# Turned attention probabilities handed between engines in halves of 512 columns

## The diff under test

The turned tile is handed over in two halves of 512 columns. `prob_turn` signals after its first four transposes (`p_half`) and after the last four (`p_turned`); `prob_high` and `prob_low` run once for each half, each waiting for its half; `prob_turn` waits for half k of the low part of the unit before ahead of overwriting half k; `prob_use` waits for one half of the low part ahead of the three products that read it. The semaphores of the high and low part count two for a unit, and the later waits for their last value are doubled.

```diff
--- before.py
+++ after.py
@@ -137,7 +137,7 @@
         srow_ok = sem("srow_ok"); hT_raw = sem("hT_raw"); key_hi_ok = sem("key_hi_ok"); keyT_done = sem("keyT_done")
         q_raw = sem("q_raw"); q_hi_ok = sem("q_hi_ok"); q_split = sem("q_split")
         sco_raw = sem("sco_raw"); sco_out = sem("sco_out"); max_ok = sem("max_ok"); exp_ok = sem("exp_ok")
-        p_turned = sem("p_turned"); pT_hi_ok = sem("pT_hi_ok"); pT_lo_ok = sem("pT_lo_ok")
+        p_half = sem("p_half"); p_turned = sem("p_turned"); pT_hi_ok = sem("pT_hi_ok"); pT_lo_ok = sem("pT_lo_ok")
         pv_done = sem("pv_done"); o_out = sem("o_out"); att_raw = sem("att_raw"); att_ok = sem("att_ok")
         edge_in = sem("edge_in"); edge_ok = sem("edge_ok"); coef_ok = sem("coef_ok")
         adj_loaded = [sem(f"adj_loaded{i}") for i in range(2)]
@@ -457,8 +457,11 @@
                 nc.vector.transpose(dst, src).then_inc(adj_turned, 1)
 
             def prob_low(w):
-                dve.wait_ge(pT_hi_ok, w + 1)
-                nc.vector.tensor_tensor(pT_lo, pT_ps[:, :], pT_hi.bitcast(f32), ALU.subtract).then_inc(pT_lo_ok, 1)
+                for k in range(2):
+                    dve.wait_ge(pT_hi_ok, 2 * w + k + 1)
+                    cols = slice(512 * k, 512 * k + 512)
+                    nc.vector.tensor_tensor(pT_lo[:, cols], pT_ps[:, cols], pT_hi[:, cols].bitcast(f32), ALU.subtract)\
+                      .then_inc(pT_lo_ok, 1)
 
             def coef_first(c):
 
@@ -679,8 +682,13 @@
                 nc.scalar.activation(a_hi[n % 2], turned[n % NT], ACT.Copy).then_inc(hi_ok, 1)
 
             def prob_high(w):
-                act.wait_ge(p_turned, w + 1)
-                nc.scalar.activation(pT_hi, pT_ps[:, :], ACT.Copy).then_inc(pT_hi_ok, 1)
+                for k in range(2):
+                    if k == 0:
+                        act.wait_ge(p_half, w + 1)
+                    else:
+                        act.wait_ge(p_turned, w + 1)
+                    cols = slice(512 * k, 512 * k + 512)
+                    nc.scalar.activation(pT_hi[:, cols], pT_ps[:, cols], ACT.Copy).then_inc(pT_hi_ok, 1)
 
             def exp_piece(b, j, i):
                 c, g = b // 2, b % 2
@@ -878,21 +886,22 @@
                 b, v = w // GB, w % GB
                 i = v // 4
                 pe.wait_ge(exp_ok, GB * b + 7 + i)
-                wait(pe, pT_lo_ok, w)
                 for k in range(2):
+
+                    wait(pe, pT_lo_ok, 2 * w - 1 + k)
                     col = P * (2 * (v % 4) + k)
                     for j in range(CT):
                         last = tr(pT_ps[:, 512 * k + P * j:512 * k + P * (j + 1)],
                                   slot[slot_of[b][j][i]][:, col:col + P], ident[:, :])
-                last.then_inc(p_turned, 1)
+                    last.then_inc(p_half if k == 0 else p_turned, 1)
 
             def prob_use(w):
                 b, v = w // GB, w % GB
                 g = b % 2
-                pe.wait_ge(pT_lo_ok, w + 1)
                 if v == 0:
                     wait(pe, o_out, b)
                 for k in range(2):
+                    pe.wait_ge(pT_lo_ok, 2 * w + k + 1)
                     t = HT * g + 2 * v + k
                     hi, lo = pT_hi[:, 512 * k:512 * (k + 1)], pT_lo[:, 512 * k:512 * (k + 1)]
                     mm(pv_ps, stat_hi[:, t, :], hi, start=v == 0 and k == 0, stop=False)
@@ -949,7 +958,7 @@
 
 
             free_after = {("y", 4): (sco_out, ONE), ("y", 5): (sco_out, ONE), ("y", 6): (acc_out, 8),
-                          ("y", 7): (pT_lo_ok, ONE), ("y", 0): (pT_lo_ok, ONE), ("y", 1): (o_out, 16),
+                          ("y", 7): (pT_lo_ok, 2 * ONE), ("y", 0): (pT_lo_ok, 2 * ONE), ("y", 1): (o_out, 16),
                           ("y", 2): (acc_out, 13), ("y", 3): (acc_out, 14), ("z", 0): (acc_out, 9),
                           ("z", 1): (acc_out, 10), ("z", 2): (acc_out, 11), ("z", 3): (acc_out, 12),
                           ("z", 4): (acc_out, 15), ("z", 5): (acc_out, 16), ("z", 6): (acc_out, 17),
```

## What the kernel has to compute

```python
def _layernorm(x, axis=-1, eps=1e-05):
    m = jnp.mean(x, axis=axis, keepdims=True)
    v = jnp.var(x, axis=axis, keepdims=True)
    return (x - m) / jnp.sqrt(v + eps)
...
    def _L0_gnn_ref(H, adj, W_l, W_r, W_h, W_g, gamma):
...
        H_l = H @ W_l
        H_r = H @ W_r
        S = H_l @ H_r.T
        beta = jax.nn.softmax(S, axis=-1)
        B = beta @ H
        O = B @ W_h @ W_g
        return adj @ H + gamma * O

    def _L1_gnn_ref(x, d_list, U, Vt, weight, filt, bias):
...
        xw = x @ weight
        Vxw = Vt @ xw
        scale = jnp.sum(d_list * filt * d_list, axis=0)
        out = U @ (scale[:, None] * Vxw)
        return out + bias
    h = jnp.maximum(_layernorm(x, axis=-1), 0.0)
    x = x + _L0_gnn_ref(h, adj, L0_gnn_W_l, L0_gnn_W_r, L0_gnn_W_h, L0_gnn_W_g, L0_gnn_gamma)
    h = jnp.maximum(_layernorm(x, axis=-1), 0.0)
    x = x + _L1_gnn_ref(h, L1_gnn_d_list, adj, adj, L1_gnn_weight, L1_gnn_filt, L1_gnn_bias)
    return x
```

## Baseline

| what | value |
|---|---|
| median of 3 runs | 1122.03 us (1121.11 to 1133.54) |
| profiled execution, its own time | 1134.83 us |
| span of the profiled execution | 1133.0 us |
| PE / DVE / ACT / POOL busy in the span | 94% / 75% / 63% / 29% |
| mean granted TensorE clock | 0.989 of full speed |

### Profiler output for the unedited kernel

How to read it: one execution, slowest core, us unless ns; L and a number is a source line. 1 busy time by engine, 2 the same in 40 slices (tenths; PEclk the granted TensorE clock), 3 DMA queues, 4 the chain that set the end, 5 groups by cost and what they waited for, 6 DMA issues and landing times.

```text
span 1133.0 us, 14523 instructions
## 1 busy us (share of the span) xinstructions
PE 1061.4 (94%) x5248; PEld 875.4 (77%) x5248; DVE 849.1 (75%) x1203; ACT 716.1 (63%) x905; POOL 323.9 (29%) x147
## 2 busy tenths in 40 slices
PE   3679999999999999999999999988999999999968
PEld 2468887887887887887887887766888888888756
DVE  4867878878878878778778778558886666688856
ACT  3666666566666666666666656547885555577745
POOL 1454444444444445444444444101000000000000
PEclk9989999999999999999999999999999999999989
DMA  9858877877877887886886797449998676699961
GB/s 206 233 163 217 211 198 202 207 211 197 214 211 194 218 221 183 216 225 182 209 229 186 200 236 263 166 162 427 430 384 313 251 286 245 229 367 405 377 252 38
DMA packets 120663, 270.93 MB, mean 239 GB/s; under 512 B 7952, under 2 KB 94736, under 8 KB 113168
## 3 DMA queue, kind: packets, MB, share of 16 engines
q1 hardware_dynamic: 113952, 267.41, 76.5%
q10 hardware_dynamic: 6640, 2.59, 1.0%
HBM read 195.00 MB, written 74.97 MB: 238 GB/s over the span
## 4 chain that ended last, share of the span: by engine, by line
PE 81%; DVE 10%; issue 3%; DMA 2%; ACT 2%; POOL 1%; ACTq 1%; SPq 0%; DVEq 0%; POOLq 0%
PE bank L874 13%; PE bank L885 9%; PE bank L898 5%; PE bank L980 5%; PE bank L982 5%; PE bank L981 5%; PE bank L900 5%; PE bank L899 5%; PE bank L985 5%; PE bank L987 4%; PE bank L913 4%; PE bank L986 4%; PE bank L915 4%; PE bank L914 4%; DVE probT L461 2%
## 5 line engine op out<-in xcount | busy, mean ns | idle before, releaser
L326 POOL TENSOR_TENSOR asplit<-turned,asplit 128x1024 fp32r<-128x1024 f32 x128 | 307.1, 2399 | 373.3 <-ACT asplit L679 373.3
L683 ACT ACTIVATE probT<-bank 128x1024 fp32r<-128x1024 f32 x128 | 131.5, 1027 | 252.7 <-PE bank L885 252.7
L437 DVE TENSOR_SCALAR_CACHE_REDUCE slots<-bank 128x1024 f32<-128x1024 f32 x128 | 156.5, 1222 | 85.8 <-PE bank L874 85.8
L461 DVE TENSOR_TENSOR probT<-bank,probT 128x1024 fp32r<-128x1024 f32 x128 | 156.3, 1221 | 78.6 <-ACT probT L683 77.2
L874 PE MATMUL bank<-keys,qsplit 128*128 128x512 f32 x768 | 202.3, 399 | 5.8 <-DVE keys L391 2.5
L874 PEld LDWEIGHTS bank<-keys,qsplit 128*128 128x128 f32 x768 | 143.3, 190 | 37.6 <-DVE slots L437 3.2
L457 DVE STREAM_TRANSPOSE turned<-adj_raw 128x1024 f32<-128x1024 f32 x128 | 158.9, 1242 | 0.3 <-issue 0.3
L692 ACT ACTIVATE slots<-slots,small 128x1024 f32<-128x1024 f32 x128 | 146.3, 1143 | 1.6 <-DVE small L444 1.5
L679 ACT ACTIVATE asplit<-turned 128x1024 fp32r<-128x1024 f32 x128 | 134.2, 1049 | 9.2 <-DVE turned L457 4.7
L885 PEld LDWEIGHTS bank<-ident,slots 128*128 128x128 f32 x1024 | 120.3, 141 | 17.1 <-issue 0.2
L885 PE MATMUL bank<-ident,slots 128*128 128x128 f32 x1024 | 133.4, 273 | 0.0
(11 more groups left out here) (153 smaller groups left out, 1784.1 us busy)
## 6 DMA issues: line engine op xcount, KB each, us to landing
slots<-adjT SPq DMA_DIRECT2D x33, 2048.0 KB, 10.1
adj_raw<-in_adj_dram SPq DMA_DIRECT2D x128, 512.0 KB, 8.4
adjT<-turned SPq DMA_DIRECT2D x128, 512.0 KB, 4.7
adj_raw<-adjT SPq DMA_DIRECT2D x23, 2048.0 KB, 9.9
xw_dram<-xw_new SPq DMA_DIRECT2D x14, 256.0 KB, 8.1
slots<-in_x_dram SPq DMA_DIRECT2D x8, 256.0 KB, 8.1
xb<-in_x_dram SPq DMA_DIRECT2D x32, 64.0 KB, 2.6
x_dram<-xb SPq DMA_DIRECT2D x8, 256.0 KB, 5.3
```

Source lines behind the costliest of these rows:

```text
L326: nc.gpsimd.tensor_tensor(a_lo[n % 2], turned[n % NT], a_hi[n % 2].bitcast(f32), ALU.subtract)\
L437: nc.vector.tensor_scalar(slot[slot_of[b][j][i]], sco_ps[:, :], -1.0, None, ALU.mult, ALU.min, accum_out=pmin[:, v:v + 1]).then_inc(sco_ou ...
L461: nc.vector.tensor_tensor(pT_lo, pT_ps[:, :], pT_hi.bitcast(f32), ALU.subtract).then_inc(pT_lo_ok, 1)
```

## On the chip

Run time went down by 1.5%.

| what | before | after |
|---|---|---|
| median of 4 runs | 1122.82 us | 1108.82 us (1101.09 to 1112.91) |
| ratio after / before | | 0.9849, 95% interval 0.9805 to 0.9893 |
| profiled execution, its own time | 1134.83 us | 1112.16 us |
| span of the profiled execution | 1133.0 us | 1110.4 us |
| PE / DVE / ACT / POOL busy in the span | 94 / 75 / 63 / 29% | 95 / 76 / 65 / 29% |

A forecast was written before the change was run, and what follows sets the result against it. The prediction took TensorE to bound the first stage, where the change acts. From 1122 us it took 10.5 us for stalls and the start and added 3 us for new waits: about 1114.5 us, range 1107 to 1123.

The forecast's parts named there:

- the price of the stalls: First stage, before the products with turned probabilities: 18 stalls of TensorE lose about 0.5 us each, 9 to 10 us.
- 1 to 2 us from the start: Start of the first stage: perhaps 1 to 2 us more won there, beside the 18 stalls.
- 12.3 us of TensorE's waits for the low part: First stage, 100 to 740 us: 18 waits before these products, longest 1.2 us, nearly all the change can win.
- TensorE bound the stage throughout: First stage: TensorE busy in nearly every slice at full clock, with the handover of the turned probabilities running beside it.
- The early signal brings rounding forward by some 0.4 us: Handover, ScalarE: rounding starts some 0.4 us earlier, half of the transposes' 1.03 us less the handover.
- Halves cost VectorE 0.08 us and ScalarE 0.14 us a cycle, off the path: Handover: two halves cost VectorE 1.31 us against 1.23 and ScalarE 1.17 against 1.03, without lengthening the path.
- the stall behind row work shrinks and stays: Cycles with VectorE late from row work: earlier rounding helps nothing, the stall shrinks only by one half, 0.58 us.
- 3 us for the waits inside transposes and products: One wait inside the eight transposes, one inside the products, 128 times each: 0 to 0.05 us a cycle, likeliest 3 us.
- the way to the slower side: Wait amid the transposes breaks their overlap of weight loads: 0.15 us a cycle, 19 us against 10 won, 1131 us.

## Afterwards

### Why the prediction was right in kind and too small in size

It forecast 7.5 us (1122 to 1114.5). The measured gain is 17 us by the ratio (12 to 22). From the first product with turned probabilities to the last one the traces show 19.2 us less: 9.0 while TensorE still has scores to do (633.2 to 624.2 us), and 10.2 in the drain behind the last scores, nine cycles long (45.2 to 35.0 us). The main cause of the outcome: the handover of the turned probabilities kept TensorE waiting, half of it in nine cycles of the drain. With the halves in those nine cycles alone the drain fell from 45.2 to 34.9 us; with the halves everywhere else and those nine whole, the stage with scores fell from 633.2 to 624.5 us.

The step that failed is the price of the stalls: 18 of them at about 0.5 us, with 1 to 2 us from the start, 10.5 us in all, where 19.2 us went. Thirteen of the 18 lie in the stage with scores. An estimate by the prediction's own price is 6.5 us for them and 1 to 2 for the start, and 9.0 were measured. The other five lie in the drain, 2.5 us by the same price, and 10.2 were measured. So the price was nearly right with scores and four times too small in the drain. The measured time lies inside the stated 1107 to 1123 us, near its lower end, because that range was wider than the whole forecast gain; that is no support for the sum.

- **That the 12.3 us of TensorE's waits for the low part are nearly all the change can win**: the place was right, the amount was not. These waits of PE fell from 16.8 to 1.8 us, and no other wait changed by as much; the time won was 19.2 us.
- **The size of the stalls, first reason: the window and the drain.** The prediction had TensorE bound the stage throughout. It took 12.3 us in 18 stalls from a window that ended at 740 us, added "1 to 2 us from the start of the stage", and gave each stall about 0.5 us. Four of the nine drain stalls lay outside the window, at the stage's end; the start has one of 0.6 us. And the 0.5 us came from cycles in which VectorE is late by its own row work. (The four normalisations of 0.59 us that the prediction counts there are a mean: one takes 1.06 to 1.42 us, beside a GpSimd operation, and three take 0.33.) In the drain nothing stands in front of the low part: transposes, a rounding of 1.03 us, a subtraction of 1.22 us and the products follow one another in a cycle of 4.9 us, of which TensorE has work for about 3.6. There every part of the handover that is shortened counts until TensorE's own work fills the cycle: the nine cycles lost 10.2 us, 1.13 us each, and after the change PE is busy in all of the 35.0 us.
- **Second reason: the idle time of PE instead of that of PEld.** In one drain cycle of the kernel before, at 730 us, PE is idle for 0.98 us and PEld for 1.42 us; the matmul in front is drawn as 0.39 us long, while the next one normally follows after 0.23 us. Over the span the two views of the same stalls in the kernel before are 16.8 us in 23 (PE) and 30.7 us in 38 (PEld):

```profile
PEld bank L898 <- DVE probT L461: 30.7, 38, 1.6
```

and in the changed kernel

```profile
PEld bank L907 <- DVE probT L463: 8.6, 15, 0.7
```

  PEld's idle time fell by 22.1 us, the two segments by 19.2 us, PE's idle time by 15.0 us. Normal spacing leaves PEld a little idle, so its figure is too high; PE's is too low; the truth lay between. The Trainium skill, page "Perfetto Trace Analysis", section "Tensor Engine Instruction (MATMUL, LD_WEIGHTS)", says that a matmul's end in the profile is estimated from its size and not observed. The traces agree: 0.39 us shown against 0.23 us of spacing.
- **The early signal brings rounding forward by some 0.4 us**: right. From the first transposing weight load to rounding it was 1.31 us before (414.30 to 415.61) and is 0.86 us after (426.09 to 426.95). Without it, and with all else in halves, the drain took 37.3 instead of 35.0 us.
- **Halves cost VectorE 0.08 us and ScalarE 0.14 us a cycle, off the path**: right in kind, and for ScalarE too large. The durations add up to more (two subtractions 2 x 0.679 = 1.36 us against 1.22, two roundings 2 x 0.596 = 1.19 against 1.03), but the second operation starts before the first has ended: a pair of subtractions keeps VectorE busy for 1.28 us and a pair of roundings ScalarE for 1.09, 0.06 more than one whole each. The Trainium skill, page "VectorE: DVE Perf Modes", section "The TRN2 errata — SBUF-src ops pay a fixed extra latency per instruction", says of operations that read from SBUF that many small ones pay a fixed cost each that a large one pays once. The subtraction reads one of its two operands from SBUF, and its 0.06 us have that sign; rounding reads from PSUM and shows the same.
- **That the stall behind row work shrinks and stays** (rounding earlier helps nothing there, one half less does): right in kind. Seven waits of PE are left with scores, 1.8 us in all, one in each block's row work:

```profile
434.54 0.16 DVE L369 SCALAR_TENSOR_TENSOR small<-small 128x4 f32<-128x4 f32 x1
434.62 1.28 DVE L463 TENSOR_TENSOR probT<-bank,probT 128x512 fp32r<-128x512 f32 x2
435.35 0.19 PEld L907 LDWEIGHTS bank<-probT,stat_hi 128*128 128x128 f32 x1 [0.68 <-DVE probT L463]
```

  VectorE is in its row work until about 434.6 and starts the first half at once (two of 0.64 us); TensorE goes on at 435.35, after that half and not after both. When the products waited for both halves, this stage took 631.5 instead of 624.2 us. When the kernel before only did the low part ahead of the row work, it took 621.2 us: VectorE's order was the cause, the halves a partial cure. That move also put the normalisations behind nearly all of a GpSimd operation beside which one in four had taken up to 1.42 us (0.34 after the move); the two effects were not separated.
- **3 us for the waits inside transposes and products, and the way to the slower side, in which a wait amid the transposes costs 0.15 us a cycle, 19 us**: wrong; no row of the trace gave the size of either, and nothing shows. Eight transposing weight loads take 1.02 to 1.03 us before and after, and with a wait inside them PE is still busy through the whole drain.

The 3.5 us by which the part behind the drain also differs between the two traces is not the change's: the same kernel before, traced twice, took 372.8 and 366.0 us there, with TensorE's wait behind one store of the output at 9.1 and 3.8 us. Left open: why the two kernels that mix whole and halved handovers need, where they are whole, 0.06 us more between transposes and rounding and 0.07 us more between rounding and subtraction. They were 2.7 us longer with scores and 1.5 us in the drain. Their rounding and subtraction signal by an increment of two there, which was not tried alone. Halves together with the low part ahead of the row work were not tried either; from 621.2 and 35.0 us, an estimate is 3 us less than the changed kernel.

### What to carry to other kernels

Before you price a wait from one window, lay windows over the fill and the drain of the pipeline too: where one engine's work gets shorter, a handover that just fitted can become the cycle, and a saving there counts in every cycle until the engine's own work fills it again. Count a stall of TensorE on its weight loads as well as on its matmuls, since the matmul's drawn length hides part of it. Where stalls come only in cycles with extra work on the handing engine, look first at that engine's order: here moving one operation ahead of the row work gained more in that stage than cutting the handover in two.

### What the runs showed of the hardware that was not expected

A wait and a signal in the middle of a row of eight 128x128 transposes cost nothing that the trace shows: 1.02 to 1.03 us for the eight weight loads either way. The part behind the drain ranged from 359.5 to 372.8 us over eight traces, longer where TensorE's wait behind one output store was longer (none to 9.1 us), while the segments in front of it repeated within 0.1 us in the one kernel that was traced twice. And a normalisation of 128x128 on VectorE took 0.33 us, but 1.42 us when it started 1.06 us into a GpSimd subtraction of 2.40 us, and it ended 0.1 us after that.
